# MoE expert rows through indirect DMAs on row lists computed on the chip

## The diff under test

The normalized nodes are written to a DRAM table (row_tab) and x, after the biases, to another (sum_tab). For each expert, small matmuls make a list of the nodes in its 120 slots (slot_tok) and of their weights (slot_prob); empty slots get a spare row. An indirect DMA on GpSimd's queue fetches an expert's rows from row_tab into SBUF, and one with addition adds the weighted results to sum_tab, after which x is read back. TensorE keeps the turning of the fetched rows. The edge adds stand in between: 30 ahead of the first fetch, then 9 in each expert. Expert 0 is written out ahead of the loop, since the biases are still combined in it by matmuls.

```diff
+EDGES_FIRST, EDGES_EACH = 30, 9
...
@@ SyncE @@
+        for tab in (row_tab, sum_tab):
+            sp.dma_start(tab[N:N + P, :], zero_tab[:, 0:D]).then_inc(sem("tab_zero"), 16)
...
         square("w2", a["w2"])
+        sp.wait_ge(moe.sem("added"), 16 * EXPERTS)
+        for nt in range(NT):
+            sp.dma_start(x[:, nt, :], sum_tab[nt * P:(nt + 1) * P, :]).then_inc(sem(f"x_back{nt}"), 16)
@@ GpSimd @@
+        def gather_rows(e):
+            pool.indirect_dma_start(x_rows[0:CAP, :], None, row_tab, rows_of(e), bounds_check=N + P - 1) \
+                .then_inc(moe.sem("rows_in"), 16)
+
+        add_edges(0, EDGES_FIRST)
+        pool.wait_ge(xn_ready, 4 * NT)
+        pool.dma_start(row_tab[0:N, :].rearrange("(t p) c -> p t c", p=P), xn[:]).then_inc(sem("row_tab_in"), 16)
+        pool.wait_ge(sem("row_tab_in"), 16)
+        pool.wait_ge(sem("slots_ready"), 1)
+        gather_rows(0)
+        pool.wait_ge(sem("slots_ready"), 2)
+        for e in range(EXPERTS):
+            pool.wait_ge(moe.sem("g_pe"), 2 * e + 2)
+            gather_rows(min(e + 1, EXPERTS - 1))
+            if e == 0:
+                pool.wait_ge(moe.sem("comb_dve"), 6)
+                pool.dma_start(sum_tab[0:N, :].rearrange("(t p) c -> p t c", p=P), x[:]).then_inc(sem("sum_tab_in"), 16)
+                pool.wait_ge(sem("sum_tab_in"), 16)
+            add_edges(EDGES_FIRST + EDGES_EACH * e, EDGES_EACH)
+            pool.wait_ge(moe.sem("y"), 2 * e + 3)
+            pool.indirect_dma_start(sum_tab, rows_of(e), y_sb[0:CAP, :], None, bounds_check=N + P - 1,
+                                    compute_op=ALU.add).then_inc(moe.sem("added"), 16)
+            pool.wait_ge(moe.sem("added"), 16 * (e + 1))
@@ VectorE, ahead of the loop (natural_low and ScalarE's natural_high go) @@
+        for e in range(EXPERTS):
+            if e >= 2:
+                dve.wait_ge(sem("slots_pe"), e - 1)
+            for nt in range(NT):
+                ins = dve.tensor_scalar(take_f[e % 2][:, nt, :], slot_iota[:, 0:CAP], rank_e[:, e, nt:nt + 1], None,
+                                        ALU.is_equal)
+            ins.then_inc(sem("slots_take"), 1)
+            if e == 0:
+                dve.wait_ge(sem("slots_pe"), 1)
+                slots_of(0, 1, 5)
+        dve.wait_ge(sem("slots_pe"), EXPERTS)
+        slots_of(1, EXPERTS - 1, 4)
@@ VectorE, expert_dve (ScalarE does the other half of y_sb; its give_t and its part of gathered_rows go) @@
-                if v == L.end[("U", 0)] + 3:
+                if first and v == L.end[("U", 0)] + 3:
                     add_results(L, e, range(4))
...
-                if v == L.end[("U", 2)] + 1 and not last:
-                    make_take(L, e + 1)
-                if v == L.end[("U", 2)] + 2:
-                    make_give(L, e)
-                if v == L.end[("U", L.chunks - 1)] + 3 and not last:
-                    gathered_rows(L, e + 1)
...
+                    if first:
+                        dve.wait_ge(L.sem("comb_pe"), 6)
+                    else:
+                        dve.wait_ge(L.sem("added"), 16 * e)
+                    dve.tensor_scalar(y_sb[0:CAP, 0:HALF], bank[4][0:CAP, :], slot_prob[0:CAP, bass.ds(e, 1)], None,
+                                      ALU.mult).then_inc(L.sem("y"), 1)
@@ VectorE, after the loop @@
-        add_results(moe, EXPERTS, stats_too=True)
+        for nt in range(NT):
+            dve.wait_ge(sem(f"x_back{nt}"), 16)
+            for h in range(2):
+                ins = dve.bn_stats(stats[:, nt, 6 * h:6 * h + 6], x[:, nt, h * HALF:(h + 1) * HALF])
+        link(ins)
@@ TensorE @@
+        for e in range(EXPERTS):
+            pe.wait_ge(sem("slots_take"), e + 1)
+            for nt in range(NT):
+                ins = pe.matmul(bank[4][0:CAP, 3 * (e - 1):3 * e] if e else bank[5][0:CAP, 0:3], take_f[e % 2][:, nt, :],
+                                tok[:, e, nt, :], start=(nt == 0), stop=(nt == NT - 1))
+            ins.then_inc(sem("slots_pe"), 1)
...
         def gather_turn(L, e):
-            pe.wait_ge(L.sem("rows_out"), 2 * e + 2)
+            if L is moe:
+                pe.wait_ge(L.sem("rows_in"), 16 * e + 16)
...
             def down(j):
-                if j == 0:
-                    pe.wait_ge(L.sem("comb_dve"), 6 * e + 6)
+                if j == 0 and first:
+                    pe.wait_ge(L.sem("comb_dve"), 6)
+                elif j == 0:
+                    pe.wait_ge(L.sem("y"), 2 * e + 1)
...
-                    if j == 0:
+                    if j == 0 and first:
                         combine(L, e, range(4))
-                    else:
+                    elif j:
                         turn(j - 1)
-                    if j == 1:
+                    if j == 1 and first:
                         combine(L, e, range(4, 6))
-                    if j == 4:
-                        turn_give(L, e)
-                    if j == C - 1:
-                        pe.wait_ge(L.sem("wt_act"), e + 1)
-                        if not last:
-                            gather(L, e + 1)
...
-        pe.wait_ge(sem("nat_lo_done"), 1)
-        gather(moe, 0)
         gather_turn(moe, 0)
-        with pe.Fori(0, EXPERTS) as e:
+        expert_pe(moe, 0, first=True)
+        with pe.Fori(1, EXPERTS) as e:
             expert_pe(moe, e)
-        combine(moe, EXPERTS)
```

More of the change, by code:

```diff
@@ L284, in program @@
     zero_tab = place("zero_tab", WF + 9216, [P, TABLE // P], F32)
+    take_f = [place(f"take_f{i}", PB[2] + 8192 + 1536 * i, [P, NT, CAP], F32) for i in range(2)]
+    tok = new("tok", [P, EXPERTS, NT, 3], F32)
+    tok_i = new("tok_i", [P, NT], I32)
+    slot_tok = new("slot_tok", [P, EXPERTS], I32)
+    slot_prob = new("slot_prob", [P, EXPERTS], F32)
+    slot_free = new("slot_free", [P, EXPERTS], F32)
+    spare_row = new("spare_row", [P, 1], F32)
+    row_tab = nc.dram_tensor("row_tab", [N + P, D], F32, kind="Internal").ap()
+    sum_tab = nc.dram_tensor("sum_tab", [N + P, D], F32, kind="Internal").ap()
     edge_tab = nc.dram_tensor("edge_tab", [TABLE, 1], F32, kind="Internal").ap()
@@ L619, in _ @@
         pool.iota(spare_i[:], [[0, 1]], base=CELLS, channel_multiplier=1).then_inc(consts, 1)
+        pool.iota(tok_i[:], [[P, NT]], base=0, channel_multiplier=1).then_inc(consts, 1)
         links = [0]
@@ L637, in _, with add_edges @@
         pool.engine_nop().then_inc(sem("xd_ready"), 1)
-        pool.wait_ge(sem("tab_zero"), 16)
+        pool.wait_ge(sem("tab_zero"), 48)
         pool.wait_ge(sem("cells_ready"), 2)
[L642 to L646, removed]
+        def add_edges(first, count):
+            for t in range(first, min(first + count, ET)):
+                pool.indirect_dma_start(edge_tab, bass.IndirectOffsetOnAxis(ap=cell[:, t:t + 1].bitcast(U32), axis=0),
+                                        ew_sum[:, t:t + 1], None, bounds_check=TABLE - 1, compute_op=ALU.add) \
+                    .then_inc(sem("edge_added"), 16)
+                pool.wait_ge(sem("edge_added"), 16 * (t + 1))
@@ new lines, in rows_of @@
+        def rows_of(e):
+            return bass.IndirectOffsetOnAxis(ap=slot_tok[0:CAP, e:e + 1].bitcast(U32), axis=0)
+        def gather_rows(e):
[5 more added lines that the diff above has]
+        pool.wait_ge(sem("row_tab_in"), 16)
@@ L809, in _ @@
         transposed_even("t3", xT32)
-        natural_high(3)
         table(ACT.Exp)
@@ L826, in gathered_high, with expert_act @@
                     .then_inc(L.sem("xe_hi"), 1)
-        def expert_act(L, e, last=False):
+        def expert_act(L, e, last=False, first=False):
             ub = unit_of(L.name)
@@ L844, in expert_act @@
                             .then_inc(L.sem("hid_hi"), 1)
-                if v == L.end[("U", 4)]:
-                    act.wait_ge(L.sem("wt_pe"), e + 1)
-                    act.activation(give_t[0:L.w, :], bank[3][0:L.w, 0:N], ACT.Copy).then_inc(L.sem("wt_act"), 1)
-                if v == L.end[("U", L.chunks - 1)] + 3 and not last:
-                    gathered_rows(L, e + 1)
                 if v == L.end[("D", L.chunks - 3)] + 3 and not last:
@@ L853, in expert_act @@
                     act.wait_ge(unit_used, (ub + v + 1) + L.units * e)
[L854 to L858, removed]
+                    if first:
+                        act.wait_ge(L.sem("comb_pe"), 6)
+                    else:
+                        act.wait_ge(L.sem("added"), 16 * e)
+                    act.activation(y_sb[0:CAP, HALF:D], bank[5][0:CAP, :], ACT.Copy,
+                                   scale=slot_prob[0:CAP, bass.ds(e, 1)]).then_inc(L.sem("y"), 1)
                 if not (last and v + SPL >= L.units):
@@ L895, in _ @@
         table(moe.func)
-        gathered_rows(moe, 0)
         gathered_high(moe, 0)
-        with act.Fori(0, EXPERTS) as e:
+        expert_act(moe, 0, first=True)
+        with act.Fori(1, EXPERTS) as e:
             expert_act(moe, e)
@@ L1054, in _ @@
         dve.wait_ge(sem("edges_in"), 5 * 16)
-        dve.wait_ge(consts, 10)
```

(61 more changed lines are left out.)

## The computation

```python
def _L1_ffn_ref(x, gate_w, c_fc, fc_bias, c_proj, proj_bias):
    ...
    cap = int(CAPACITY_FACTOR * n * k / E)             # 120
    ...
    top_logits, top_idx = jax.lax.top_k(logits, k)
    ...
    exp_rank = jnp.cumsum(exp_mask.reshape(k * n, E), axis=0) - 1
    ...
    cb_weight = jnp.einsum('kne,knc->nec', exp_weights, rank_oh)
    sec_mask = (cb_weight != 0).astype(x.dtype)
    exp_batches = jnp.einsum('nec,nd->ecd', sec_mask, xt)          # gather
    h = jnp.einsum('ecd,edh->ech', exp_batches, c_fc) + fc_bias
    h = jax.nn.gelu(h, approximate=False)
    exp_out = jnp.einsum('ech,ehd->ecd', h, c_proj) + proj_bias
    out = jnp.einsum('nec,ecd->nd', cb_weight, exp_out)            # combine
    return out.reshape(B, T, D)
...
x = x + _L1_ffn_ref(_layernorm(x, axis=-1)[None], ...)[0]
```

## The kernel as it stood

| what | value |
|---|---|
| time, median of 3 runs | 2296.76 us (2291.88 to 2298.84) |
| the profiled execution's own time | 2295.85 us |
| its span in the profile | 2294.1 us |
| busy over the span: TensorE, VectorE, ScalarE, GpSimd | 89%, 70%, 45%, 19% |
| start of expert 0's first up block to the last result in SBUF (chain of waits) | 773.25 to 1605.80 us |
| last result in SBUF to the last statistics of x, after expert 7 | 1605.80 to 1615.00 us |
| probabilities ready to expert 0's first up matmul | 764.49 to 773.25 us |
| one add of 1 of the 6 result parts to x on VectorE (chain of waits) | about 0.6 us |
| moved by DMA, page's slices of 57 us: the expert loop | 295 to 355 GB/s |
| moved by DMA, page's slices of 57 us: the last layer, last six slices | 361, 369, 398, 376, 364, 282 GB/s |

### Its profile

The page is one execution under the profiler, slowest core; times in us unless marked ns, Lnnn a source line. Parts: engine busy times, 40 slices in busy tenths (PEclk is TensorE's granted clock), DMA queues, the critical chain, the costliest instruction groups (busy, mean ns, idle before and its releaser), DMA issues.

```text
span 2294.1 us, 28141 instructions
## 1 busy us (share of the span) xinstructions
PE 2035.5 (89%) x9185; PEld 1447.1 (63%) x9185; DVE 1598.0 (70%) x2495; ACT 1037.7 (45%) x1586; POOL 443.0 (19%) x261
## 2 busy tenths in 40 slices
PE   3999999685678799999999999999878797999998
PEld 3558998344354577777777777777648664555553
DVE  5787798868444688888889898898554576353342
ACT  1001333443021487877778787878234213343231
POOL 0000699923434323232300000000000000000000
PEclk7699999897788899999999999999989897999999
DMA  5002333010031398989898898988302232999997
GB/s 175 0 0 105 137 126 129 19 56 19 1 89 1 99 355 295 334 320 329 313 333 327 307 338 306 346 310 341 112 4 108 84 115 106 361 369 398 376 364 282
DMA packets 97831, 469.60 MB, mean 205 GB/s; under 512 B 25984, under 2 KB 28544, under 8 KB 53472
## 3 DMA queue, kind: packets, MB, share of 16 engines
q1 hardware_dynamic: 78632, 467.07, 53.9%
q0 software_dynamic: 14256, 0.06, 1.4%
q10 hardware_dynamic: 4872, 1.55, 0.3%
HBM read 466.42 MB, written 2.21 MB: 204 GB/s over the span
## 4 chain that ended last, share of the span: by engine, by line
PE 74%; DVE 14%; DMA 5%; issue 4%; ACT 2%; ACTq 1%; DVEq 0%; SPq 0%
PE bank L343 17%; PE bank L345 16%; PE bank L344 16%; PE bank L2114 5%; DMA raw<-in_w_up 4%; PE bank L1783 2%; PE bank L1784 2%; PE bank L1883 2%; PE bank L2004 2%; DVE w_lo L338 2%; PE bank L1928 2%; DVE x_res L1461 2%; PE bank L1681 1%; DVE w_lo L488 1%; DMA raw<-in_c_fc 1%
## 5 line engine op out<-in xcount | busy, mean ns | idle before, releaser
L338 DVE TENSOR_TENSOR w_lo<-raw,w_hi 128x1024 fp32r<-128x1024 f32 x616 | 744.2, 1250 | 222.3 <-ACT w_hi L333 210.8
L333 ACT ACTIVATE w_hi<-raw 128x1024 fp32r<-128x1024 f32 x612 | 633.0, 1057 | 560.1 <-PE bank L345 545.3
L643 POOL DMA_INDIRECT edge_tab<-ew_sum,cell x99 | 189.7, 1916 | 376.5 <-DMA edge_tab<-ew_sum,cell 367.6
L343 PE MATMUL bank<-w_hi,hid_hi 128*120 128x512 f32 x512 | 209.2, 409 | 8.0 <-DVE x_res L1461 6.6
L343 PE MATMUL bank<-w_hi,xe_hi 128*120 128x512 f32 x512 | 208.1, 406 | 1.6 <-DVE xe_lo L1443 1.6
L344 PE MATMUL bank<-w_lo,hid_hi 128*120 128x512 f32 x512 | 201.8, 394 | 0.0
L345 PE MATMUL bank<-w_hi,hid_lo 128*120 128x512 f32 x512 | 201.7, 394 | 0.0
L345 PE MATMUL bank<-w_hi,xe_lo 128*120 128x512 f32 x512 | 201.5, 394 | 0.0
L344 PE MATMUL bank<-w_lo,xe_hi 128*120 128x512 f32 x512 | 201.4, 393 | 0.0
L488 DVE TENSOR_TENSOR w_lo<-raw,w_hi 128x1024 fp32r<-128x1024 f32 (+1 forms) x92 | 98.8, 1097 | 130.1 <-ACT w_hi L483 130.1
L2114 PE MATMUL bank<-raw,act_sb 128*64 128x512 f32 (+1 forms) x704 | 162.5, 615 | 11.7 <-DVE x_res L1461 10.6
(11 more groups left out here) (386 smaller groups left out, 3742.6 us busy)
## 6 DMA issues: line engine op xcount, KB each, us to landing
raw<-in_c_fc SPq DMA_DIRECT2D x128, 1024.0 KB, 5.6
raw<-in_c_proj SPq DMA_DIRECT2D x128, 1024.0 KB, 6.3
raw<-in_w_down SPq DMA_DIRECT2D x80, 1024.0 KB, 8.9
raw<-in_w_up SPq DMA_DIRECT2D x40, 1024.0 KB, 11.5
raw<-in_w SPq DMA_DIRECT2D x10, 1024.0 KB, 5.8
raw<-in_wq SPq DMA_DIRECT2D x4, 1024.0 KB, 7.9
raw<-in_wk SPq DMA_DIRECT2D x4, 1024.0 KB, 4.8
wf<-in_wf SPq DMA_DIRECT2D x1, 4096.0 KB, 16.4
```

The lines of the kernel that those rows point to most:

```text
L333: act.activation(w_hi[u % SPL][:], raw[n % RAW][:, u % 2, :], ACT.Copy).then_inc(hi_done, 1)
L338: dve.tensor_tensor(w_lo[u % SPL][:, 0:w], raw[(u // 2) % RAW][:, u % 2, 0:w], w_hi[u % SPL][:, 0:w].bitcast(F32), ALU.subtract).then_inc( ...
L343: pe.matmul(o, lh, rh, start=start, stop=False)
L643: pool.indirect_dma_start(edge_tab, bass.IndirectOffsetOnAxis(ap=cell[:, t:t + 1].bitcast(U32), axis=0), ew_sum[:, t:t + 1], None, bounds_ ...
```

## On the chip

The kernel now needs 1.1% less time.

The changed kernel takes 2272.47 us (median of 4 runs, 2268.08 to 2272.77) against 2296.6 us (2291.88 to 2298.84): 24 us or 1.1% less, ratio 0.9893 with a 95% interval of 0.9874 to 0.9913. It is faster, clear of the interval. The time lies in the range that was given, and it is 20 us above the likeliest value.

What follows compares the result with a forecast made beforehand. TensorE was taken to bound the expert loop. 66 us of relief less 4 at the head, 7 at the end and 10 for stalls gave 45 us saved: 2252 us, range 2232 to 2280.

Steps and rivals of the forecast that it cites:

- the range that was given: Whole kernel: 2232 to 2280 us, with chances of 0.87 for faster, 0.05 for within 0.3%, 0.08 for slower.
- the likeliest value: Whole kernel: 2252 us expected, 45 us saved.
- 66 us of TensorE's work and waits: Expert loop: combine out of 7 experts 36 us, gather and turning out of 8 25 us, waits for VectorE about 5.
- The main cause: Expert loop: TensorE, 99% busy, is the limit, so its removed work leaves the path; about 104 us per expert before.
- VectorE has room: Expert loop: VectorE loses about 6 of 91 us per expert and stays under TensorE's new 95.
- The 10 us taken off for stalls on weights and VectorE: Expert loop: weights and rows need nearly 370 GB/s, possible with little room against 361 to 398; 10 us allowed.
- The strongest way to the other side: Expert loop: DMA stays at 320 to 340 GB/s, experts take about 103 us, whole about 2303; chance of slower 0.08.
- The start of the experts, +4 us forecast: Ahead of expert 0: indirect fetch (1.6 us issue, 4.2 landing) and list replace 5 us of matmuls and evictions.
- The end, +7 us forecast: After the last expert: a scatter and a read of x replace a tail of 9 us, about 7 us more.

## Afterwards

### Why the prediction was right, and where it was off

The forecast took 66 us of TensorE's work and waits off and put 4 us on at the start of the experts, 7 us at their end and 10 us for stalls: 45 us saved, where 24 were measured.

**The main cause.** TensorE set the pace of the expert loop, and the change took 8 us of its work out of each expert: the matmuls that picked rows and those that spread results. The seven later experts went from 103.8 to 98.2 us each, 39.4 us in all. With those matmuls put back as idle work, and the rows still fetched and added by DMA, they took 103.4 us each and the kernel 2308.5 us against 2294.3 us before (ratio 1.0067): without the lighter TensorE the change would be a loss. This step of the prediction was right, its price too.

**VectorE has room.** Right. It was said to stay under TensorE; its busy share stayed at 88% of the loop (638.9 of 727 us before, 602.1 of 687.4 us after). With almost no rows and no edge adds in the loop it did the same 601.5 us of work in 671 us, so it was not what held the loop at 687. TensorE's waits for the low parts of the weights (w_lo), which VectorE makes, are there, and VectorE in turn waited for ScalarE and ScalarE for the DMA. The waits of TensorE and ScalarE after (us in total, times, longest), from 787 to 1580 us:

```profile
PE bank L353 <- DVE w_lo L348: 18.5, 24, 2.7
```

```profile
ACT w_hi L343 <- DMA raw<-in_c_fc: 33.7, 23, 5.0
ACT w_hi L343 <- DMA raw<-in_c_proj: 29.4, 33, 2.2
```

Before, in the same stretch, ScalarE waited 12.4 us for weights:

```profile
ACT w_hi L333 <- DMA raw<-in_c_proj: 12.4, 11, 2.4
```

Such a wait alone is no loss: with TensorE's work put back ScalarE waited 42 us for weights and TensorE was idle for 2. The chain of waits tells more: the experts' weights (raw<-in_c_fc, raw<-in_c_proj) hold 1% of it before and 8% after. Part 4 of the two pages, before and then after:

```profile
PE bank L343 17%; PE bank L345 16%; PE bank L344 16%; PE bank L2114 5%; DMA raw<-in_w_up 4%; PE bank L1783 2%; PE bank L1784 2%; PE bank L1883 2%; PE bank L2004 2%; DVE w_lo L338 2%; PE bank L1928 2%; DVE x_res L1461 2%; PE bank L1681 1%; DVE w_lo L488 1%; DMA raw<-in_c_fc 1%
```

```profile
PE bank L353 13%; PE bank L355 13%; PE bank L354 13%; DMA raw<-in_c_fc 7%; PE bank L2184 6%; DVE w_lo L348 4%; DMA raw<-in_w_up 4%; PE bank L1847 2%; PE bank L1848 2%; ACT w_hi L343 2%; PE bank L1947 2%; PE bank L1992 2%; DMA raw<-in_c_proj 1%; PE bank L1745 1%; DVE w_lo L498 1%
```

**The 10 us taken off for stalls on weights and VectorE were the mis-sized term.** TensorE was idle for 19.1 of the 687.4 us of seven experts, against 7.3 of 727 us before. Its work alone is 664 us, its busy time with only 8 rows in the loop's transfers; that would allow 94.8 us per expert, and 98.2 were measured: 7 x 3.4, about 23 us lost in place of 10, of which 19 are idle time and 4 a longer busy time. The prediction saw that weights and rows would need nearly 370 GB/s and took the 361 to 398 GB/s of the last layer for the room there is. In this loop the share of busy DMA engines came to 0.98 at 353 GB/s, while a slice of the last layer still moved 402 GB/s; the one rate is no measure of the other. Nor is a proportion from the loop before, where 324 GB/s at a share of 0.87 would make 372 at a full one. The last layer reads through eight buffers and the loop through four; more buffers in the loop were not tried. The Trainium skill's page HBM Reference, in "Specifications (TRN2)", gives a core about 358 GB/s as its share and says that one streaming alone measures well above that, about 425 GB/s: the last layer's 402 agrees, the loop's 353 at a full share does not reach it, and no run here shows why.

**Of what the loss consists.** With 8 rows in place of 120 in the loop's transfers, the seven experts took 674.8 us in place of 687.4 and the kernel's ratio to before fell from 0.9893 to 0.9838: 12.6 us by either. As an estimate, 112 rows fewer in a fetch and an addition are 0.92 MB, at 353 GB/s 2.6 us per expert and 18 us for seven, so the bytes alone can account for it. Without the edge adds in the loop it fell to 0.9887 only, 1.4 us, and in the profile of its fastest execution 7 us. Without either, 671.6 us were left, 7 us over TensorE's 664; whether the weights' rate alone makes these 7 us stays open. Moving the fetch to the middle of an expert, away from the addition, changed nothing (689.0 us), so it is not that the two transfers stand together. How the 12.6 us divide between fetch and addition was not tried.

One stall on weights in the chain of waits after, some 13 us behind the second expert's end, and the window of its end:

```profile
1002.83 1.24 DVE w_lo L348
1004.22 10.33 DMA raw<-in_c_fc
1014.64 1.07 ACT w_hi L343
1015.73 1.24 DVE w_lo L348
1017.01 0.50 PE bank L353
1017.74 0.32 PE bank L355
1018.06 0.43 PE bank L353
1018.49 0.43 PE bank L354
```

```profile
1015.00:1020.00 5.00, 3.02 (x10) 2.24 (x10) 4.27 (x4) 4.28 (x5) 1.81 (x1) 0.77 1.04 395
```

A piece of weights that lands in 7.0 us at the median took 10.3 us. TensorE had 10 records in 5 us, and after the pause its matmuls take 0.43 us each where they took 0.23: the mean granted clock of this window is 0.77, so part of it ran at the lower level (1.2 GHz). A stall costs a little more than its own length.

**The strongest way to the other side** was that the DMA engines stay at 320 to 340 GB/s and the gain turns into waits, about 2303 us in all. Part of this came: the engines did fill, and over a third of the 9.0 us that TensorE's busy time would allow per expert (103.8 - 94.8) went into waits, but they moved 353 GB/s, enough for the rest.

**The start of the experts, +4 us forecast, was +7.5 us.** The forecast priced the fetch of expert 0's rows and mentioned the list without a price of its own. It is the lists that stand on the path: TensorE makes those of all eight experts before it turns the first rows. TensorE after, in order of time:

```profile
774.71 8.56 PE L2038 MATMUL bank<-tok,take_f 128*120 128x3 f32 x42 [1.14 <-DVE take_f L1490]
783.13 1.84 PE L2061 MATMUL bank<-ident,x_rows 120*128 120x120 f32 x8
787.65 0.78 PE L353 MATMUL bank<-w_hi,xe_hi 128*120 128x512 f32 x1 [2.68 <-DVE xe_lo L1507]
```

42 records of three columns take 8.56 us, 0.2 us each, at a granted clock of 0.50; the loading of their weights, 120 columns for each record, keeps TensorE's weight load busy for all of it. The fetch was issued at 775.07 us and is not waited for. Then VectorE reads the lists, clears y_sb and give_t, and only after that makes xe_lo. Expert 0's first matmuls also run at 0.43 us each for the first 4.6 us (787.65 to 792.27 us), with the granted clock still at 0.50 (1.2 GHz) after this stretch of pauses and small work. Before, the matmuls that picked its rows stood there, and the first up matmuls already took 0.23 us; 11 matmuls at 0.2 us more are 2.2 us. Expert 0 gained 1.4 us where its lighter work was worth 3.

**The end, +7 us forecast, was +6.0 us.** Right. The chain after:

```profile
1578.63 0.75 DVE y_sb L1561
1579.50 0.94 issue
1580.44 6.25 DMA sum_tab<-y_sb,slot_tok
1586.71 0.33 SPq L569
1587.07 0.43 SPq L569
1587.55 5.73 DMA x_res<-sum_tab
1593.30 1.30 DVE stats L1605 x2
```

Addition and reading back take two landings of about 6 us in a row.

**Not in the sum:** two more tables are cleared by DMA at the start, and the first normalization begins at 21.19 us in place of 19.26.

So the mechanism and the sign were right, and of the four terms only two held: 66 us of relief less 23 (not 10) for stalls, less 7.5 (not 4) at the head and 6 at the end leave 29.5 us. The profiles show 23.3: the experts' probabilities were ready 6.8 us later, expert 0 gained 1.6 us less, and the rest of the kernel took 2.9 us less, which leaves under 1 us open.

### What to carry to other kernels

Taking work off the engine that sets the pace pays only down to the next limit, and a stream that was nearly full (DMA share 0.87) becomes it; so price a saving against the byte rate that this very loop holds at the new pace. Here neither another stage's best rate (361 to 398 GB/s) nor the loop's own by proportion (372) foretold the 353 that came. Moving data work from an engine to the DMA queues is not free there: 1 MB of rows per expert (a fetch and an addition of 0.49 MB each) took back 1.8 of some 9 us. And what is prepared for all iterations at once stands ahead of the first, 8.6 us of TensorE's time here; preparing the first one's alone and then starting was not tried.

### What the runs showed of the hardware

Indirect transfers take longer beside a stream of weights. Issues after (the last number is the median, in us, from issue to landing):

```profile
edge_tab<-ew_sum,cell POOLq DMA_INDIRECT x99, 6.5
...
x_rows<-row_tab,slot_tok POOLq DMA_INDIRECT x9, 8.8
...
sum_tab<-y_sb,slot_tok POOLq DMA_INDIRECT x8, 11.1
```

And in the variant without edge adds in the loop, where only the 30 ahead of it are left:

```profile
edge_tab<-ew_sum,cell POOLq DMA_INDIRECT x30, 3.0
```

The same add of 128 single elements lands in 3.0 us where the DMA engines are mostly free, and in 6.5 us at the median where most of them run beside the weights (4.2 us before). Spread over the experts, nine in each, the edge adds end at 1539 us in place of 1147, still unneeded until 1758 us. The Trainium skill's page DMA: Bandwidth & Descriptors, in "SWDGE vs HWDGE vs iDMA", says that GpSimd's and the other engines' transfers come through different queues inside each DMA engine, which takes them in turn; a small transfer that waits for its turn beside large ones agrees with these landings, and no run here looks into the queues.
